# First attention stage: where the routing waits for its scatters, where the rank products stand, and how its small VectorE operations are written

**Trace summary.** One profiled execution on the slowest core, in us unless ns is written; L12 is line 12 of the kernel. 1 busy time (PEld: TensorE's weight loads), 2 busy tenths in 40 slices (PEclk: granted clock), 3 DMA queues, 4 the chain that ended last, 5 costly groups with the idle time before them and its releaser, 6 DMA issues. The chain is left out here.

```text
span 2658.0 us, 55354 instructions
## 1 busy us (share of the span) xinstructions
PE 2123.6 (80%) x14820; PEld 1829.2 (69%) x14820; DVE 1704.7 (64%) x4711; ACT 1154.1 (43%) x3713; POOL 1052.0 (40%) x1237
## 2 busy tenths in 40 slices
PE   5577777518889999728988888898888899569988
PEld 4456655407677777517887878787878788469977
DVE  5476767623554444337777778787877777576656
ACT  2111111004334444326666666666666666544422
POOL 3265666641111111175555555555545530230054
PEclk8777877758889999959999999999999999879989
DMA  9877666235545555553222222222222210433354
GB/s 319 302 279 264 241 244 238 103 121 152 148 133 168 166 169 165 175 114 49 42 51 54 53 54 53 50 52 49 52 50 50 51 33 17 140 116 114 117 182 144
DMA packets 222497, 337.13 MB, mean 127 GB/s; under 512 B 27707, under 2 KB 156347, under 8 KB 221115
## 3 DMA queue, kind: packets, MB, share of 16 engines
q1 hardware_dynamic: 168691, 241.20, 27.8%
q0 software_dynamic: 53504, 92.32, 14.5%
HBM read 139.68 MB, written 193.74 MB: 125 GB/s over the span
## 5 line engine op out<-in xcount | busy, mean ns | idle before, releaser
L1803 ACT ACTIVATE ga_probs<-bank,ga_bias 128x128 f32<-128x128 f32 (+1 forms) x512 | 215.3, 434 | 244.3 <-DVE ga_bias L1942 243.9
L320 POOL DMA_INDIRECT first_rows_by_expert<-rf_rows,rf_idx x256 | 250.7, 979 | 95.6 <-issue 80.6
L449 PE MATMUL bank<-gu,fe_xT 128*128 x1152 | 266.9, 355 | 7.9 <-issue 6.5
L449 PEld LDWEIGHTS bank<-gu,fe_xT 128*128 128x128 f32 x1152 | 187.2, 194 | 90.4 <-issue 88.7
L1572 POOL DMA_INDIRECT ga_even_sum<-first_results_by_expert,ga_places_now x128 | 223.8, 1748 | 63.9 <-issue 36.6
L432 POOL COPY fe_weight<-fe_xb 128x1 f32 x288 | 55.8, 194 | 468.4 <-DMA fe_xb<-first_rows_by_expert 399.0
L531 DVE SCALAR_TENSOR_TENSOR fe_gated<-fe_silu,fe_weight,bank 128x96 f32<-128x96 f32 x288 | 90.6, 314 | 228.8 <-PE bank L457 155.5
L1665 PE MATMUL bank<-ga_kr,ga_q 128*128 128x128 f32 (+1 forms) x1024 | 213.4, 332 | 18.2 <-issue 13.1
L1572 POOL DMA_INDIRECT ga_odd_sum<-first_results_by_expert,ga_places_now x128 | 193.5, 1512 | 39.0 <-issue 37.2
L1811 ACT ACTIVATE ga_probs<-ga_probs,ga_rinv 128x128 f32<-128x128 f32 (+1 forms) x512 | 207.9, 467 | 0.0
L1349 POOL DMA_INDIRECT rows_by_expert<-ro_rows,ro_idx x64 | 64.6, 1010 | 322.5 <-DVE ro_idx L1325 307.9
(11 more groups left out here) (364 smaller groups left out, 6735.3 us busy)
## 6 DMA issues: line engine op xcount, KB each, us to landing
rows_by_expert<-zeros SPq DMA_DIRECT2D x8, 9472.0 KB, 35.2
fe_xb<-first_rows_by_expert SPq DMA_DIRECT2D x288, 144.0 KB, 2.2
first_results_by_expert<-fe_y SPq DMA_DIRECT2D x288, 128.0 KB, 2.2
ex_xb<-rows_by_expert SPq DMA_DIRECT2D x80, 128.0 KB, 2.0
results_by_expert<-ex_y SPq DMA_DIRECT2D x80, 128.0 KB, 1.7
gu<-in_gu SPq DMA_DIRECT2D x1, 6144.0 KB, 22.1
gu<-in_gu SPq DMA_DIRECT2D x4, 1408.0 KB, 10.2
first_rows_by_expert<-zeros SPq DMA_DIRECT2D x33, 144.0 KB, 1.8
```

The lines of the kernel that those rows point to most:

```text
L320: self.nc.gpsimd.indirect_dma_start(out=by_expert[:, :], out_offset=bass.IndirectOffsetOnAxis(ap=self.idx[:, b, k, s:s + 1], axis=0), in_= ...
L449: last = nc.tensor.matmul(gu_banks[b % 2][:, 0:GU0], xT[:, b % TURNED, k, :], w["gu"][:, bass.ds(e, 1), k, :], start=(k == 0), stop=(k == ...
L1803: last = nc.scalar.activation(probs[:, r, c], s[:, c], ACT.Exp, bias=bias[:, r, tile:tile + 1], accum_out=rsum[:, r, tile:tile + 1])
```

**Old kernel.**

| what | value |
| --- | --- |
| time, median of 3 runs | 2657.97 us |
| the profiled execution: its own time, its span | 2659.76 us, 2658.0 us |
| TensorE busy over the span | 2123.6 us (80%) |
| VectorE busy over the span | 1704.7 us (64%) |
| GpSimd busy over the span | 1052.0 us (40%) |
| row numbers ready (L310), 16 times, first and last start | 112.4 us and 562.7 us |
| scatters (L320), 256 times, median of one | 960 ns |
| scatters, first and last start | 115.3 us and 583.6 us |
| from 240 to 268 us: TensorE, VectorE, GpSimd busy | 21.84, 20.31 and 15.08 us |
| from 240 to 268 us: granted TensorE clock | 0.79 of full speed |

**Computes.**

```python
x = x + lightning_attention(layernorm(x)) @ Wout + bout      # 16 heads of 16, block by block with decay
h = layernorm(x)
probs = softmax(h @ gate_weight.T)                            # 32 experts
top_vals, top_idx = top_k(probs, 8)
renorm = top_vals / clip(sum(top_vals), 1e-12)
cum = cumsum(renorm)
num_keep = minimum(sum(cum < 0.8) + 1, 8)
active = arange(8) < num_keep
rw = top_vals * active
rw = rw / clip(sum(rw), 1e-12)
# every token goes to its kept experts (hidden size 96, silu gate), weighted with rw
```

**Modification.**

- The scatters count on two semaphores, one for each buffer. GpSimd no longer waits for them ahead of the inverse deviation; VectorE waits for those of its buffer ahead of `normalise`, which overwrites the buffer.
- TensorE does the rank products behind the output projection of the next step, no longer ahead of it.
- On VectorE the statistics of step t + 2 come ahead of `low`, and `divide` comes ahead of `copy_v`.
- The running sum is kept in rows with four leading zeros, so that each of its three rounds is one addition without a copy. `dropped` takes the place of `active` and of the operation that made `found` of it. The choice is written once, as bf16. The rows for what is not kept come from a table with a part for each buffer, and no longer move on by an addition in each step.

```diff
@@ -99,11 +99,12 @@
         self.mx, self.rsum, self.tsum = sb("mx", [P, T]), sb("rsum", [P, T]), sb("tsum", [P, T])
         self.expd = sb("expd", [P, T, E0])
         self.probs, self.replaced = sb("probs", [P, T, E0 + 8]), sb("replaced", [P, T, E0 + 8])
-        self.top, self.found, self.active, self.kept = (sb(name, [P, T, 8]) for name in ("top", "found", "active", "kept"))
-        self.cum = sb("cum", [P, 2, T, 8])
-        self.chosen, self.chosen_bf = sb("chosen", [P, T, E0]), sb("chosen_bf", [P, T, E0], BF16)
+        self.top, self.found, self.dropped, self.kept = (sb(name, [P, T, 8]) for name in ("top", "found", "dropped", "kept"))
+        self.cum = sb("cum", [P, 2, T, 4 + 8])
+        self.chosen = sb("chosen", [P, T, E0], BF16)
         self.comb, self.slot = sb("comb", [P, T, E0]), sb("slot", [P, T, E0])
-        self.slots, self.unkept, self.spare = (sb(name, [P, T, 8]) for name in ("slots", "unkept", "spare"))
+        self.slots, self.unkept = (sb(name, [P, T, 8]) for name in ("slots", "unkept"))
+        self.spare = w["spare_rows"][:].rearrange("p (b t s) -> p b t s", b=2, t=T)
         self.next_slot = sb("next_slot", [P, E0])
         self.idx = sb("idx", [P, 2, T, K0], I32)
 
@@ -112,7 +113,7 @@
         self.pool_chain = sem("pool_chain")
         self.rstd_ready = sem("rstd_ready")
         self.rows_ready = sem("rows_ready")
-        self.scattered = sem("scattered")
+        self.scattered = [sem("scattered_0"), sem("scattered_1")]
         self.rows_turned = sem("rows_turned")
         self.high_ready = sem("high_ready")
         self.hT_ready = sem("hT_ready")
@@ -127,7 +128,7 @@
         self.idx_ready = sem("idx_ready")
         self.begun = sem("begun")
         self.apart = sem("apart")
-        self.steps = Chain(nc.vector, self.chain, 38)
+        self.steps = Chain(nc.vector, self.chain, 32)
 
     def per_token(self, a, width):
         return a.unsqueeze(2).to_broadcast([P, self.T, width])
@@ -135,10 +136,10 @@
     def begin(self, dve):
         nc = self.nc
         nc.vector.memset(self.probs[:, :, E0:], NOT_KEPT).then_inc(self.begun, 1)
-        nc.vector.memset(self.active[:], 1.0).then_inc(self.begun, 1)
+        nc.vector.memset(self.dropped[:], 0.0).then_inc(self.begun, 1)
+        nc.vector.memset(self.cum[:], 0.0).then_inc(self.begun, 1)
         dve.wait_ge(self.router_high_ready, 1)
         nc.vector.tensor_copy(self.next_slot[:], self.w["first_slot0"][:]).then_inc(self.begun, 1)
-        nc.vector.tensor_copy(self.spare[:], self.w["spare_rows"][:].rearrange("p (t s) -> p t s", t=self.T)).then_inc(self.begun, 1)
         nc.vector.tensor_tensor(self.router[1][:], self.w["router"][:], self.router[0][:], ALU.subtract).then_inc(self.router_ready, 1)
         dve.wait_ge(self.begun, 4)
 
@@ -156,19 +157,18 @@
             chain.add(nc.vector.bn_aggr(self.mv[:, k], self.stats[:, k]))
         nc.vector.bn_aggr(self.mv[:, self.T - 1], self.stats[:, self.T - 1]).then_inc(self.var_ready, 1)
 
-    def inverse_deviation(self, pool, n, reused=True):
-
-        nc = self.nc
-        if reused:
-            pool.wait_ge(self.scattered, 16 * K0 * self.T * (n - 1))
+    def inverse_deviation(self, pool, n):
         pool.wait_ge(self.var_ready, n + 1)
         pool.sem_inc(self.apart, 1)
-        nc.gpsimd.tensor_scalar(self.veps[:], self.mv[:, :, 1], LN_EPS, None, ALU.add).then_inc(self.pool_chain, 1)
+        self.nc.gpsimd.tensor_scalar(self.veps[:], self.mv[:, :, 1], LN_EPS, None, ALU.add).then_inc(self.pool_chain, 1)
         pool.wait_ge(self.pool_chain, n + 1)
-        nc.gpsimd.tensor_tensor(self.rstd[:], self.veps[:], self.w["minus_half"][:, 0:self.T], ALU.pow).then_inc(self.rstd_ready, 1)
-
-    def normalise(self, dve, n, b, x):
+        self.nc.gpsimd.tensor_tensor(self.rstd[:], self.veps[:], self.w["minus_half"][:, 0:self.T], ALU.pow).then_inc(self.rstd_ready, 1)
+
+    def normalise(self, dve, n, b, x, turns):
+
         dve.wait_ge(self.rstd_ready, n + 1)
+        if turns is not None:
+            dve.wait_ge(self.scattered[b], 16 * K0 * self.T * turns)
         for k in range(self.T):
             self.nc.vector.tensor_scalar(self.rows[:, b, k, 0:C], x[:, k], self.mv[:, k, 0:1], self.rstd[:, k:k + 1],
                                          ALU.subtract, ALU.mult).then_inc(self.rows_ready, 1)
@@ -235,23 +235,21 @@
         chain.wait()
         chain.add(nc.vector.reciprocal(self.rsum[:], self.tsum[:]))
         chain.wait()
-        chain.add(nc.vector.tensor_tensor(cum[:, 0], top[:], self.per_token(self.rsum[:], 8), ALU.mult))
+        chain.add(nc.vector.tensor_tensor(cum[:, 0, :, 4:], top[:], self.per_token(self.rsum[:], 8), ALU.mult))
         chain.wait()
         a = 0
         for d in (1, 2, 4):
-            chain.add(nc.vector.tensor_copy(cum[:, 1 - a, :, 0:d], cum[:, a, :, 0:d]))
-            chain.add(nc.vector.tensor_tensor(cum[:, 1 - a, :, d:8], cum[:, a, :, d:8], cum[:, a, :, 0:8 - d], ALU.add))
+            chain.add(nc.vector.tensor_tensor(cum[:, 1 - a, :, 4:], cum[:, a, :, 4:], cum[:, a, :, 4 - d:12 - d], ALU.add))
             chain.wait()
             a = 1 - a
 
     def keep_by_share(self, dve):
         nc, chain = self.nc, self.steps
-        chain.add(nc.vector.tensor_scalar(self.active[:, :, 1:8], self.cum[:, 1, :, 0:7], THRESHOLD, None, ALU.is_lt))
-        chain.wait()
-        chain.add(nc.vector.tensor_tensor(self.kept[:], self.top[:], self.active[:], ALU.mult))
-        chain.add(nc.vector.tensor_scalar(self.found[:], self.active[:], -NOT_KEPT, NOT_KEPT, ALU.mult, ALU.add))
-        chain.wait()
-        chain.add(nc.vector.tensor_tensor(self.found[:], self.found[:], self.kept[:], ALU.add))
+        chain.add(nc.vector.tensor_scalar(self.dropped[:, :, 1:8], self.cum[:, 1, :, 4:11], THRESHOLD, NOT_KEPT, ALU.is_ge, ALU.mult))
+        chain.wait()
+        chain.add(nc.vector.scalar_tensor_tensor(self.kept[:], self.dropped[:], 0.0, self.top[:], ALU.is_equal, ALU.mult))
+        chain.wait()
+        chain.add(nc.vector.tensor_tensor(self.found[:], self.dropped[:], self.kept[:], ALU.add))
         chain.add(nc.vector.reduce_sum(self.tsum[:], self.kept[:], AX.X))
         chain.wait()
         chain.add(nc.vector.tensor_scalar(self.tsum[:], self.tsum[:], 1e-12, None, ALU.max))
@@ -266,9 +264,8 @@
         for k in range(self.T):
             chain.add(nc.vector.match_replace(self.replaced[:, k], self.found[:, k], self.probs[:, k], -9.0))
         chain.wait()
-        nc.vector.tensor_tensor(self.chosen_bf[:], replaced, probs, ALU.not_equal).then_inc(self.chosen_ready, 1)
-        chain.add(nc.vector.tensor_tensor(self.chosen[:], replaced, probs, ALU.not_equal))
-        chain.wait()
+        nc.vector.tensor_tensor(self.chosen[:], replaced, probs, ALU.not_equal).then_inc(self.chosen_ready, 1)
+        dve.wait_ge(self.chosen_ready, n + 1)
         chain.add(nc.vector.tensor_tensor(self.comb[:], self.chosen[:], probs, ALU.mult))
         chain.wait()
         chain.add(nc.vector.tensor_tensor(self.rows[:, b, :, C:], self.comb[:], self.per_token(self.rsum[:], E0), ALU.mult))
@@ -277,7 +274,7 @@
         nc, T, w = self.nc, self.T, self.w
         pe.wait_ge(self.chosen_ready, n + 1)
         before, totals = bank[:, 0:T * E0], bank[:, T * E0:(T + 1) * E0]
-        picks = self.chosen_bf[:].rearrange("p t e -> p (t e)")
+        picks = self.chosen[:].rearrange("p t e -> p (t e)")
         nc.tensor.matmul(before, w["earlier"][:], picks, start=True, stop=False, skip_group_check=True)
         for d in range(1, T):
             nc.tensor.matmul(before[:, d * E0:T * E0], w["ones"][:], picks[:, 0:(T - d) * E0], start=False, stop=(d == T - 1),
...
@@ -305,10 +302,9 @@
         for k in range(T):
             chain.add(nc.vector.max(self.slots[:, k], self.slot[:, k]))
         chain.wait()
-        chain.add(nc.vector.scalar_tensor_tensor(self.unkept[:], self.slots[:], 0.0, self.spare[:], ALU.is_equal, ALU.mult))
+        chain.add(nc.vector.scalar_tensor_tensor(self.unkept[:], self.slots[:], 0.0, self.spare[:, b], ALU.is_equal, ALU.mult))
         chain.wait()
         nc.vector.scalar_tensor_tensor(self.idx[:, b], self.slots[:], -1.0, self.unkept[:], ALU.add, ALU.add).then_inc(self.idx_ready, 1)
-        chain.add(nc.vector.tensor_scalar(self.spare[:], self.spare[:], float(T * K0 * P), None, ALU.add))
         chain.add(nc.vector.tensor_copy(self.places[:, bass.ds(n * T, T)], self.slots[:]))
         chain.wait()
         chain.done()
@@ -319,7 +315,7 @@
         for s in range(K0):
             self.nc.gpsimd.indirect_dma_start(
                 out=by_expert[:, :], out_offset=bass.IndirectOffsetOnAxis(ap=self.idx[:, b, k, s:s + 1], axis=0),
-                in_=self.rows[:, b, k], in_offset=None).then_inc(self.scattered, 16)
+                in_=self.rows[:, b, k], in_offset=None).then_inc(self.scattered[b], 16)
 
 
 def first_experts(nc, ctx, banks, w, weights_loaded, down_loaded, zeroed, routing, xlast, rows_by_expert, results_by_expert,
```

(43 more changed lines are left out.)

**Estimate beforehand.** The prediction took a loop between VectorE and TensorE to bound the first attention stage. 15 steps of 1.9 us plus 3 us gave about 31 us, 28 us of it kept: 2630 us, range 2612 to 2648.

**Outcome.** Change in run time: -0.32%.

The changed kernel takes 2653.7 us (median of 20 runs), against 2663.07 us for the kernel before (20 runs). The ratio is 0.9968 with a 95% interval from 0.9953 to 0.9983: about 8 us faster, where 28 us had been forecast. One of the 20 runs after took 3166.3 us at a granted clock of 0.629 (0.892 to 0.900 in the others) and has no part in the ratio.

The account below looks back on a forecast made before the run.

Parts of the forecast that it names:

- VectorE's stretch sets the pace together with TensorE's, as a loop: First attention stage: each step is a loop between VectorE and TensorE, so shortening VectorE's part shortens the step.
- The division into the wait ahead of the copy of V, and six operations dropped, 1.6 us a step: VectorE: the 1.13 us division fits into its 1.92 us wait, dropped operations save 0.5 us; together 1.6 us a step.
- The output projection in the idle time saves nothing where VectorE sets the pace, and 0.3 us a step elsewhere: TensorE's wait for the choice: output projection partly fills it, saving an estimated 0.3 us a step where TensorE runs behind.
- The moved waits for scatters, 3 us in all: GpSimd starts scatters earlier without its wait; little of VectorE's 12.9 us wait lies on the loop, so 3 us in all.
- the rival, that VectorE would stand there in GpSimd's stead: Late scatters stall VectorE, holding up TensorE: 2 us in each of 15 steps, about 2688 us; slower by over 0.5%: 0.04.
- The tail gives nothing more, as its 32 scatters run back to back: Tail of the stage: no further gain, since its 32 scatters run back to back from the last statistics.
- The sum: Whole change: 15 steps of 1.9 us and 3 us, about 31 us, of which 28 us was kept.

**Why the prediction was wrong.**

Main cause of the measured outcome: the rank products were moved behind the output projection, which let that projection run some 3 us earlier, while VectorE was choosing experts (it now starts 2.95 us ahead of the rank products, and started 0.48 us behind them). From then on the granted clock of TensorE was low in a larger share of the stretch that sets the pace, from the start of VectorE's operation that writes the low half of hT, the input of the projections, to the copy of V: 0.74 of full speed on average in place of 0.84. The stretch, TensorE's, grew from 15.81 to 17.13 us a step for the same 136 products, which took back three quarters of the 1.72 us by which the rest of the step, VectorE's stretch, had become shorter. Undoing this move alone in the changed kernel brought it from 2653.7 to 2639.6 us (ratios to the kernel before 0.9968 and 0.9921); this move alone in the kernel before made it slower, 2672.82 against 2660.2 us; and the changed kernel with nothing more than a wait for the choice ahead of the output projection took 2639.06 us (ratio 0.9925), with TensorE's stretch at 15.26 us and a clock of 0.87.

- **VectorE's stretch sets the pace together with TensorE's, as a loop: right.** In the trace before, VectorE waited for V in 12 steps (16.9 us in all) and 33.9 us for scores, all of it in TensorE's stretch. When one stretch became shorter and the other longer, the step followed their sum: 13.92 + 15.81 = 29.7 us before, 12.20 + 17.13 = 29.3 us after. But TensorE's stretch is itself not of a fixed length, see below.
- **The division into the wait ahead of the copy of V, and six operations dropped, 1.6 us a step: right in the main.** VectorE's stretch fell by 1.72 us, in 13 steps 22.4 us. 1.13 us of it is the division. The forecast took the wait of one step, 1.92 us, for all; the mean was 1.4 us and the shortest 1.0 us. So the division did not hide wholly: in the kernel with the added wait, whose TensorE stretches are the shortest of the changed kernels, the copy of V starts some 0.36 us behind the last product of V in 11 of 13 steps, where it started 0.04 us behind it before the change.
- **The output projection in the idle time saves nothing where VectorE sets the pace, and 0.3 us a step elsewhere: wrong, and this is the step that failed.** The forecast counted on nothing or a small gain from moving the rank products behind the output projection; the term had the wrong sign. TensorE's stretch rose by 1.32 us a step, 17.2 us in 13 steps. The prediction took the length of that stretch as given, though the kernel before has stretches of 13.9 and of 18.1 us for the same 136 products, at clocks of 0.98 and 0.69. That spread is larger than any term of the sum.
- **The moved waits for scatters, 3 us in all: the size can't be told apart from nothing.** With the waits put back on GpSimd the changed kernel took 2658.56 us, 5 us more by the medians and 6 us by the ratios, with overlapping intervals. The scatters now start 2.9 to 3.0 us behind their row numbers in each of the first 14 steps, where in every second step it had been 5 us or more, and VectorE stood at the moved wait for only 0.2 us from 100 to 460 us, so the rival, that VectorE would stand there in GpSimd's stead, did not come about.
- **The tail gives nothing more, as its 32 scatters run back to back: the outcome right, the reason half.** From the last row numbers to the start of the last scatter it was 20.9 us before and 20.8 us after. Only 16 scatters run back to back there: GpSimd sat idle for 14.67 us ahead of them until the last row numbers were ready.
- **The sum.** In the profiled executions: the first row numbers 2.5 us later, 13 steps 5.9 us shorter (385.67 and 379.73 us), the last two 1.5 us shorter (64.67 and 63.12 us), in all 5.0 us. The first row numbers came about 3 us later than before in the kernels with the rank products back or with the added wait as well; why is open. With the output projection kept behind the choice the changed kernel took 2639.6 us (rank products back) and 2639.06 us (added wait), 9 us above the 2630 us of the forecast but within its range from 2612 to 2648 us. With the added wait the 15 steps between the first and the last row numbers took 419.4 us, against 450.3 us before: 30.9 us less, close to the 31 us of the forecast's sum. But 0.55 us a step of that is TensorE's stretch at a clock of 0.87 in place of 0.84, which the forecast had no term for; that the sum comes out so near is in part luck.

What is shown is that the time of the output projection decides how much of the fast clock falls on the projections behind the low half of hT. Why it does is open. A first explanation, that any work in the idle time costs clock there, does not carry the loss: with 12 useless products per step in that idle time, TensorE's stretch was 16.07 us at 0.81 in the kernel before (15.81 us at 0.84 without them) and 15.86 us at 0.83 in the changed kernel with the rank products back (15.70 us at 0.84 without them). The second, that one long idle stretch a step is needed, doesn't hold either, as the last of these kernels was fast at 2640.27 us with no wait for the choice over 2.1 us. What is left is the position: with the output projection ahead of the choice (after the change, and with that move alone in the kernel before) TensorE has less to do between the choice and the low half (busy 5.94 of 8.22 us after, 6.78 of 8.25 us with the added wait), and the clock there is 0.65 after the change and 0.55 with that move alone. It was often still low when the projections began; the Q projection that started at 267.94 us started its products 0.21 us apart, the low level, for 2.5 us. But the kernel with the added wait has 0.65 between the choice and the low half as well, so an average over that stretch doesn't explain it. What differs is where in the step the low level falls. In the changed kernel's stretch from 410.14 to 428.35 us the clock was at the low level from about 404 to 420 us, so for the first 10 us of the stretch; in its short one from 382.32 to 397.71 us it rose at about 386 us. With the added wait it was high when the stretch from 365.82 to 380.86 us began, and low only from about 367 to 371 us; the other low time of that step lay from 357 to 364 us, in the idle time and the output projection, outside TensorE's stretch. What sets these times is not shown.

The Trainium skill, page "TensorE: Matmul & The Clock Gate", "Part 1: The HAM clock gate", says that the clock has two levels and that how busy TensorE has been of late decides between them; its section "HAM oscillation — how this bites in real kernels" advises against long idle gaps. The two levels agree with this trace (products of 256 columns start 0.12 or 0.21 us apart). That the clock falls in such a gap agrees too: with the added wait it went from 1.00 to 0.50 within 3.78 us of idle time. By that advice alone, the changed kernel, whose waits for the choice are 2.2 us at most where one step of the kernel before has 4.36 us, should have had the higher clock. Here TensorE's idle time from 100 to 500 us fell from 105.75 to 54.18 us (400 us less the busy time), and the clock fell with it, from 0.77 to 0.71.

**What to carry to other kernels.**

When two engines hand a step to each other, cut the step at the hand-over marks and read the granted clock in TensorE's stretch by itself, before any sum: the same products may differ by more than the change is worth, here 13.9 and 18.1 us for 136 products. Work of TensorE that is pulled forward into a wait was not free here; compare such a move with the same kernel in which that work waits: one added wait gained 11 us by the ratios and 15 us by the medians. A low-level gain on the other engine should be tested apart from such a reordering, since the two may cancel.

**What the runs showed of the hardware.**

- The same 136 products took 13.9 us at a granted clock of 0.98 and 18.1 us at 0.69. Which value a step got followed a pattern in two-step periods in two kernels (0.69, 0.83, 0.69, 0.83 after the change from the third step of the stretch on, and with the rank products alone moved throughout) and was nearly constant in another (0.89 in 11 of 13 steps with the added wait, and TensorE's stretch 15.0 us in each of these).
- The mean clock of a stage says little about its time: in the changed kernel with the rank products back, 12 more products per step raised it from 0.76 to 0.88 from 100 to 500 us and changed the time by less than can be measured (2639.6 and 2640.27 us, ratios 0.9921 and 0.9933 with overlapping intervals). Between the choice and the low half of hT it went from 0.66 to 1.00; TensorE's stretch behind that, which sets the pace, stayed at 0.84 and 0.83.
- Adding a wait to TensorE, for the choice of experts ahead of the output projection, made the changed kernel faster: 2653.7 to 2639.06 us, ratios 0.9968 (0.9953 to 0.9983) and 0.9925 (0.9897 to 0.9952).
